# A new order of TensorE's work in a four-layer fp32 transformer kernel: attentions in a fixed sequence, chain steps ranked first, loads in TensorE's order

## What was changed

`TURNS` fixes the sequence of the 16 attentions: in each round phases 0, 1, 2 and 4, each for both batches. An attention's first scores also wait until all but four heads of what came before are transposed. `rank` used to prefer steps outside the attentions, then the lower batch; now it prefers the kinds in `CHAINS`, then attention steps together with all steps of phases 4 and 5, then the rest. `HELD` goes from 6 banks to 4. `FIRST` moves the assumed earliest times, gives the rotary table's step (`rot`) one of 40, and has a row of its own, `SECOND`, for the batches after the first. SyncE's list now follows TensorE's order instead of one written by hand, and the first loads of `w_ckv`, `w_1` and `w_2` wait until `w_o` has landed. The steps and their instructions stay the same.

```diff
--- before.py
+++ after.py
@@ -262,18 +262,25 @@
 
 
 
-FIRST = {"ctxT": 2.5, "stats": 3.5, "kproj": 6.0, "vproj": 8.0, "qproj": 11.0, "out": 13.0, "ff1": 14.0, "qk": 25.0, "halves": 25.0}
+FIRST = {"ctxT": 6.0, "stats": 8.0, "kproj": 8.5, "vproj": 11.0, "qproj": 14.0, "out": 22.0, "ff1": 40.0, "qk": 40.0, "ckv": 40.0,
+         "rot": 40.0, "halves": 40.0}
+SECOND = {"ctxT": 15.0, "stats": 16.0}
 TO_VECTOR, TO_MATRIX, TABLE = .28, .15, 1.3
 
 
 ATT = {"values": 0, "probsT": 1, "again": 1, "flipped": 1, "scores": 2}
 
-
-SLACK, HELD = .04, 6
+TURNS = [at for b in range(0, B, SLOTS) for at in ((0, b), (0, b + 1), (1, b), (1, b + 1), (2, b), (2, b + 1), (4, b), (4, b + 1))]
+
+
+SLACK, HELD = .04, 4
+
+CHAINS = {"hT", "mscores", "mprobsT", "mvalues", "mctxT", "mgate", "cq", "stackT", "again", "out"}
 
 
 def rank(st):
-    return (st[0] in ATT, st[2], ATT.get(st[0], 3))
+
+    return (0 if st[0] in CHAINS else 1 if st[0] in ATT or st[1] in (5, 4) else 2, ATT.get(st[0], 3), st[2])
 
 
 def urgency(st):
@@ -306,7 +313,7 @@
         return TO_VECTOR if pe and to != "PE" else TO_MATRIX if to == "PE" and not pe else .06
 
     def ready(st, to):
-        t = FIRST.get(st[0], 0.0) if st[2] < SLOTS else 0.0
+        t = (SECOND if st[2] else FIRST).get(st[0], 0.0) if st[2] < SLOTS else 0.0
         for other, part, later in needs(st):
             e = end(other, part)
             if e is None:
@@ -336,7 +343,7 @@
             st = steps[at]
             kind, p, _, i = st
             what = PHASES.get(p)
-            if kind == "scores" and i == 0 and heads and heads[-1][3] != H - 1:
+            if kind == "scores" and i == 0 and (len(heads) % H or TURNS[len(heads) // H] != (p, b)):
                 continue
             if kind == "scores" and i and heads[-1] != (kind, p, b, i - 1):
                 continue
@@ -348,6 +355,8 @@
                 n0 = head.get(("scores", p, b, i))
                 if n0 != turn["probsT"] or turn["values"] < (n0 + 3 - PTS) // 4 + 1:
                     continue
+            if kind == "scores" and len(heads) % H == 0 and turn["probsT"] < len(heads) - 4:
+                continue
             if kind == "scores" and sum(1 for h, g in zip(holder, gone) if g is None and h[0][0] in ("scores", "probs", "flipped")) + TOGETHER[what] > HELD:
                 continue
             if kind == "values" and head.get(("scores", p, b, 4 * i)) != 4 * turn["values"]:
@@ -820,44 +829,43 @@
             sp.dma_start(pos_raw[:, :], pos_in.partition_broadcast(P).rearrange("p a t -> p (a t)")).then_inc(pos_loaded, 16)
             sp.dma_start(iota[:, :], consts["iota"]).then_inc(pos_loaded, 16)
             sp.dma_start(rot_tab[:, :, :], by_k(consts["rot"])).then_inc(rot_tab_loaded, 16)
+            sp.wait_ge(wo_loaded, 16)
             sp.dma_start(w_ckv[:, :], l1["ckv_w"]).then_inc(ckv_loaded, 16)
             load_ff(0)
 
-            for r in range(ROUNDS):
-                b, c = SLOTS * r, SLOTS * r + 1
-                last = r == ROUNDS - 1
-
-                wait_filled(sp, ("qproj", 0, c, 3))
-                wait_filled(sp, ("vproj", 0, c, 3))
-                load_kvq(3)
-                wait_filled(sp, ("out", 0, c, 0))
-                load_o(3)
-                wait_filled(sp, ("ff2", 6, c, 0))
-                load_mlp()
-                wait_filled(sp, ("down", 5, c, 0))
-                load_ff(3)
-                if not last:
-                    wait_filled(sp, ("qproj", 4, c, 3))
-                    wait_filled(sp, ("vproj", 4, c, 3))
-                    load_kvq(0)
-                    wait_filled(sp, ("hT", 10, b, 0))
+            def last_of(*steps):
+                return max(steps, key=matrix_order.index)
+
+
+            for step in matrix_order:
+                kind, phase, b, i = step
+                s, more, two = b % SLOTS, b + SLOTS < B, range(b - b % SLOTS, b - b % SLOTS + SLOTS)
+                if kind in ("qproj", "vproj") and (phase == 0 or more) and step == last_of(
+                        *((k, phase, c, 3) for c in two for k in ("qproj", "vproj"))):
+                    wait_filled(sp, step)
+                    load_kvq(3 if phase == 0 else 0)
+                elif kind == "out" and phase in (0, 4) and (phase == 0 or more) and step == last_of(
+                        *((kind, phase, c, 3) for c in two)):
+                    wait_filled(sp, (kind, phase, b, 0))
+                    load_o(3 if phase == 0 else 0)
+                elif kind == "ff2" and phase == 6 and step == last_of(*((kind, 6, c, 3) for c in two)):
+                    wait_filled(sp, (kind, phase, b, 0))
+                    load_mlp()
+                elif kind == "down" and step == last_of(*((kind, 5, c, 3) for c in two)):
+                    wait_filled(sp, (kind, phase, b, 0))
+                    load_ff(3)
+                elif kind == "hT" and phase == 10 and more:
+                    wait_filled(sp, step)
                     load_ctx(b + SLOTS)
                     load_masks(b + SLOTS)
-                store(b)
-                if not last:
-                    sp.wait_ge(stored[0], 16 * (r + 1))
-                    load_x(b + SLOTS)
-                    wait_filled(sp, ("out", 4, c, 0))
-                    load_o(0)
-                    wait_filled(sp, ("hT", 10, c, 0))
-                    load_ctx(c + SLOTS)
-                    load_masks(c + SLOTS)
-                    wait_filled(sp, ("ff2", 10, c, 0))
-                    load_ff(0)
-                store(c)
-                if not last:
-                    sp.wait_ge(stored[1], 16 * (r + 1))
-                    load_x(c + SLOTS)
+                elif kind == "ff2" and phase == 10 and i == 3:
+                    if more and step == last_of(*((kind, 10, c, 3) for c in two)):
+                        wait_filled(sp, (kind, phase, b, 0))
+                        load_ff(0)
+                    store(b)
+                    if more:
+                        sp.wait_ge(stored[s], 16 * (b // SLOTS + 1))
+                        load_x(b + SLOTS)
 
             for s in range(SLOTS):
                 sp.wait_ge(stored[s], 16 * ROUNDS)
```

## The computation

```python
# layers 0 and 3
q = layernorm(x, ln_q_g, ln_q_b) @ Wq * scale            # 256 -> 16 heads of 64
k, v = jnp.split(media @ Wkv, 2, axis=-1)                # 128 -> 2 * 1024
sim = jnp.einsum('bhid,bhjd->bhij', q, k)
sim = jnp.where(media_mask[:, None, None, :], sim, neg_inf)
out = jnp.einsum('bhij,bhjd->bhid', jax.nn.softmax(sim, axis=-1), v)
x = x + jnp.tanh(attn_gate) * (out @ Wo)
h = layernorm(x, ln_ff_g, ln_ff_b)
x = x + jnp.tanh(ff_gate) * (jax.nn.gelu(h @ W1, approximate=False) @ W2)
# layer 1
x = rms_norm(hidden_states, ln_in_w)
mixed = jnp.where(vm, x @ v_qkv, x @ l_qkv)
q, k = apply_rotary(q, k, position_ids, l)
ctx = sdpa(q, k, v, causal=True)
hidden_states = residual + jnp.where(vm, ctx @ v_dense, ctx @ l_dense)
cctx = sdpa(cq, ck, cv, causal=False)
hidden_states = hidden_states + cctx @ cdense_w
v_out = jax.nn.silu(mi @ v_gate) * (mi @ v_up) @ v_down
l_out = jax.nn.silu(mi @ l_gate) * (mi @ l_up) @ l_down
hidden_states = hidden_states + jnp.where(vm, v_out, l_out)
# layer 2
memory_proj = jnp.einsum('bme,de->bmd', memory, W_mem)
attn = jax.nn.softmax(hidden_states @ memory_proj^T / sqrt(D), axis=-1)
gate = jax.nn.sigmoid(jnp.concatenate([hidden_states, memory_context], axis=-1) @ W_gate + b_gate)
fused = rmsnorm(hidden_states + gate * memory_context, norm_w)
```

## Baseline

| what | value |
|---|---|
| median of 3 runs | 1045.13 us (1043.48 to 1046.08) |
| profiled execution | 1044.83 us; its span in the trace 1042.9 us |
| TensorE matmul (PE) busy | 941.3 us, 90% |
| TensorE weight load (PEld) busy | 705.2 us, 68% (overlaps PE) |
| VectorE (DVE) busy | 505.6 us, 48% |
| ScalarE (ACT) busy | 433.0 us, 42% |
| mean granted TensorE clock | 0.941 |
| DMA | 37.69 MB, mean 36 GB/s |

### Its profile

The page is one execution under the profiler, slowest core; times in us unless marked ns, Lnnn a source line. Parts: engine busy times, 40 slices in busy tenths (PEclk is TensorE's granted clock), DMA queues, the critical chain, the costliest instruction groups (busy, mean ns, idle before and its releaser), DMA issues.

```text
span 1042.9 us, 16740 instructions
## 1 busy us (share of the span) xinstructions
PE 941.3 (90%) x6224; PEld 705.2 (68%) x6224; DVE 505.6 (48%) x1867; ACT 433.0 (42%) x1077; POOL 39.0 (4%) x60
## 2 busy tenths in 40 slices
PE   0998989989899799799898899999989979988986
PEld 0766767666677587578677686776557758766865
DVE  0269552656441452674474376445644145257531
ACT  0466543232313443564666463333231253266631
POOL 3000000000000000000000100000000000000000
PEclk9999999996899899989899999999697999998999
DMA  9220001400000002020012200140000000110000
GB/s 325 69 82 1 1 1 41 163 3 1 1 1 1 1 1 81 1 82 12 21 46 99 84 8 1 41 163 2 1 2 1 1 1 1 44 38 1 1 11 11
DMA packets 23248, 37.69 MB, mean 36 GB/s; under 512 B 2401, under 2 KB 17329, under 8 KB 23169
## 3 DMA queue, kind: packets, MB, share of 16 engines
q1 hardware_dynamic: 20656, 29.97, 8.6%
q0 software_dynamic: 912, 3.51, 0.9%
q10 hardware_dynamic: 1600, 3.15, 0.9%
HBM read 35.57 MB, written 1.05 MB: 35 GB/s over the span
## 4 chain that ended last, share of the span: by engine, by line
PE 78%; DVE 8%; issue 7%; ACT 3%; DMA 3%; SPq 1%; POOL 0%; POOLq 0%; ACTq 0%; DVEq 0%
PE bank L993 32%; PE bank L1007 16%; PE bank L898 7%; PE bank L982 5%; PE bank L943 4%; PE bank L1016 4%; PE bank L970 4%; PE bank L922 3%; DVE masked L1451 2%; DMA rot_tab<-const_rot 2%; ACT probs L1268 1%; DVE probs L1469 1%; DMA out<-x 1%; DVE stats L1351 1%; ACT probsT L1286 1%
## 5 line engine op out<-in xcount | busy, mean ns | idle before, releaser
L1268 ACT ACTIVATE probs<-masked,negmax 128x256 f32<-128x256 f32 x256 | 127.0, 498 | 46.0 <-DVE negmax L1451 32.8
L1451 DVE CUSTOM_DVE_ANT_0 masked<-bank,media 128x256 f32<-128x256 f32 x256 | 95.1, 420 | 50.7 <-PE bank L898 38.3
L993 PE MATMUL bank<-hT,w_gu 128*128 128x256 f32 (+1 forms) x384 | 86.9, 388 | 0.1
L1469 DVE TENSOR_SCALAR probs<-probs,rsum 128x256 f32<-128x256 f32 x256 | 81.8, 362 | 4.6
L943 PE MATMUL bank<-ident,probs 128*128 128x128 f32 x512 | 69.0, 279 | 14.2 <-DVE probs L1469 11.8
L993 PEld LDWEIGHTS bank<-hT,w_gu 128*128 128x128 f32 (+1 forms) x384 | 69.9, 184 | 16.3 <-issue 2.0
L1286 ACT ACTIVATE probsT<-bank 128x512 f32<-128x512 f32 (+1 forms) x128 | 60.2, 550 | 48.9 <-PE bank L922 27.4
L1177 ACT ACTIVATE probsT<-bank 128x512 f32<-128x512 f32 x88 | 48.9, 590 | 75.2 <-PE bank L943 75.0
L943 PEld LDWEIGHTS bank<-ident,probs 128*128 128x128 f32 x512 | 57.4, 142 | 29.0 <-issue 24.2
L898 PE MATMUL bank<-kT,qT 64*128 64x256 f32 x512 | 68.3, 393 | 1.0 <-ACT probsT L1177 0.8
L993 PE MATMUL bank<-hT,w_q 128*128 128x256 f32 x256 | 67.1, 419 | 2.2 <-ACT hT L1208 2.2
(11 more groups left out here) (158 smaller groups left out, 1423.6 us busy)
## 6 DMA issues: line engine op xcount, KB each, us to landing
w<-L_W SPq DMA_DIRECT2D x8, 1024.0 KB, 7.8
w_kv<-L_Wkv SPq DMA_DIRECT2D x6, 512.0 KB, 4.6
w_q<-L_Wq SPq DMA_DIRECT2D x3, 1024.0 KB, 7.2
w_o<-L_Wo SPq DMA_DIRECT2D x3, 1024.0 KB, 5.6
w_gu<-L_v_gate SPq DMA_DIRECT2D x2, 688.0 KB, 4.2
w_gu<-L_l_gate SPq DMA_DIRECT2D x2, 688.0 KB, 5.5
w_gu<-L_v_up SPq DMA_DIRECT2D x2, 688.0 KB, 6.7
w_gu<-L_l_up SPq DMA_DIRECT2D x2, 688.0 KB, 9.1
```

What stands on the lines that cost most here:

```text
L993: last = mm(bank_of(key)[0:rows, cols], stationary, moving, start=(n == 0), stop=(n == len(terms) - 1))
L1268: last = nc.scalar.activation(probs[:, m % PROBS, t, :], masked[:, m % MASKED, t, :], ACT.Exp, bias=negmax[:, m % SMALL, t:t + 1], scale=-1.0,
L1451: last = nc.vector.tensor_tensor_reduce(out=less, in0=bank_of(step)[:, t * T:t * T + cols], in1=mask, scale=1.0, scalar=BIG, op0=ALU.add, ...
L1469: last = ts(p_t, p_t, rsum[:, m % SMALL, t:t + 1], None, ALU.mult)
```

## Timing with the edit

The edit saved 3.6% of the run time.

The changed kernel takes 1006.01 us in the median of 4 runs (1003.44 to 1009.87), against 1044.31 us for the kernel before (4 runs; the 1045.13 us above is the median of three of them): a ratio of 0.9639, 95% interval 0.9596 to 0.9681. The profiled execution took 1003.44 us.

The account below looks back on a forecast made before the run. TensorE was taken to bound the kernel, so only its idle time and lowered-clock time could be won. The sum was 1045 - 10 - 10 - 7 = 1018 us, between 990 and 1042.

Parts of the forecast that it names:

- the start: First 27 us: moving the rotary table's step behind 40 us lets transposes and projections start earlier, winning 10 of 11.7 us.
- the waits inside: TensorE's waits for normalized activations (19.9 us) and probabilities (11.8 us): chain steps first, dense filler during attentions, win 10 us.
- the clock: Narrow attention heads, clock 0.73 in 275:300 and 0.51 in 740:760: dense steps spread among them bring back about 7 us.
- Holding back the feed-forward weights: At the start: leaves the loads of the projections' weights and x more of the bandwidth, which ran at 326 GB/s.
- The rival: At 16 attention entries: four banks and draining make TensorE wait 2.7 us each, 43 us, giving 1076 us; slower 0.11.

## Review

### Why the prediction was right, and which of its steps were not

**The main cause.** The prediction's direction and time held, 1018 us forecast with a range of 990 to 1042 and 1006.0 us measured. That the sum came so near is in part luck: its three terms were 10 us for the start, 10 us for the waits inside and 7 us for the clock, and about 0, 16 and 22 us came, so that one miss made good the other. The gain is the work of the new rank: put into the kernel before alone, with six banks, the old earliest times and the old loads, it gives 1003.3 us, a ratio of 0.9602 (0.9572 to 0.9632), against 0.9639 for the whole change. Within the rank it hangs on the term that takes the dense steps of phases 4 and 5 (layer 1's MLP, layer 3's attention block; which of the two it needs was not tried) beside the attention steps and ahead of all other dense steps: without that term the same kernel takes 1051.1 us, a ratio of 1.0087 (1.0056 to 1.0118). Chain kinds first, alone, gave 0.9995 (0.9964 to 1.0027), and with attention steps ahead of dense steps as well, the lower batch first, 0.9951 (0.9914 to 0.9988).

All this shows in the two stretches behind the narrow attentions, 325 to 550 us and from 800 us on. There TensorE stood idle for 42.5 us before, 12.4 us with the rank alone, 48.3 us with the rank without the term, and 17.9 us with the whole change. TensorE's waits for normalized activations there, 17.4 us before, are 0.2 us with the rank alone and none with the whole change. The orders that `schedule()` gives show why. In the old one a batch went through the MLP, layer 2 and the queries of layer 3 before the MLP of the other, and when the later batch came to its normalization for layer 3 only attention steps were left to lie under it; in the new one the gate and up steps of the later batch lie between the steps of the first batch's layer 2, and most of the later batch's own key and value projections of layer 3 are kept until just ahead of that normalization. Without the term those waits nearly go too (3.7 us), but waits for the next round's context, the MLP's activations and probabilities come in their place.

**The start, 10 us forecast: nothing came.** The step said that without the wait of 11.7 us for the rotary table the projections would start as soon as weights and x land. The wait went and the first projection started at 19.69 us instead of 28.92 us, but then TensorE stood again, and idle time in the first 30 us was 30.00 - 4.18 = 25.8 us before and 30.00 - 4.45 = 25.6 us after. VectorE builds the rotary selection from position numbers, and that step stood in its order ahead of the first statistics: VectorE sat 9.41 us until the iota load landed and worked on the statistics only at 27.43 us, so TensorE had its first normalized tile at 30.36 us (32.41 us before). Moving the position step back as well brought that tile at 23.35 us and the time to 998.8 us. ScalarE's order holds the start too: it stood 14.53 us for the gates' load before it copied the first transposed context, and it is this copy that TensorE's wait of 12.6 us ahead of its first projection ends on; moving the step was not tried. Holding back the feed-forward weights, the other half of the step, did not bring the loads in sooner either: from issue to landing the query weights took 8.7 us before and 8.8 us after, the output weights 14.7 and 14.6 us. The failed step is that I took a wait off one engine and did not look for the next engine's wait on the same group of loads.

**The waits inside, 10 us forecast out of 31.7: the right term, too small, and with a loss that was not in the sum.** The step was that short chain steps first, with dense steps kept as filler, take a third of the waits for normalized activations (19.9 us) and for probabilities (11.8 us). Behind the first 30 us TensorE's idle time fell by 75.8 - 59.6 = 16.2 us. The waits for normalized activations there went almost wholly, from 19.9 us to 8.6 - 6.9 + 1.7 = 3.4 us, both forms of the normalization counted; those for probabilities only from 11.8 to 8.3 us. The two stretches of the later layers gained 24.6 us, and the narrow self- and cross-attentions lost 32.2 - 17.7 = 14.5 us. A part of that loss is that the same windows now hold more of the narrow work (1447 and 1316 matmuls against 1371 and 1254); the rest was not taken apart.

**The clock, 7 us forecast: about 22 us came, mostly from another place, and the rank alone is as fast without it.** The step was that dense steps spread among the narrow heads bring the clock back there. Busy time times the missing part of the clock, stretch by stretch, gives 59 us before and 37 us after. I had looked for it among the narrow heads (150 to 325 and 650 to 800), where it was 38 us before and is still 33 us after. In the two stretches of the later layers it went from 19 to 2 us. There the clock had fallen behind waits, six times in all: after the 5.8 us wait at 436 to 442 us it was 0.70 and 0.62 up to 450 us, with TensorE busy through all of the last 5 us. So that wait was worth more than its length, 8.4 us instead of 5.8. The Trainium skill says under "TensorE: Matmul & The Clock Gate", Part 1, that the default state is the throttled one and that activity releases it; those rows agree, but the 0.51 of the kernel before in 740:760, with TensorE busy for 20.00 of 20 us, is not explained by it.

With the rank alone the later layers gained as much (19 to 4 us), but the narrow heads lost it again (38 to 53 us), so that the lost clock stayed at 57 us in all and the gain was idle time, 101.6 to 68.8 us, and 8 us of busy time that the clock does not explain. With four banks as well the lost clock is 33 us. So the order of the rank did not raise the clock among the narrow heads; only with the four banks beside it did the clock rise there.

**The rival, 1076 us through four banks: they cost time in the old order, less than feared and in other waits, and none that can be measured with the rank.** The rival had every attention's entry wait for probabilities. Four banks alone, in the old order, cost 1.4% (1.0105 to 1.0174) and 16.0 us of idle time, but the wait for probabilities stayed (11.8 to 11.6 us); those for transposed probabilities (2.5 to 9.2 us) and for normalized activations (19.9 to 27.5 us, both forms) grew. With the new rank six and four banks took 1003.3 and 1000.1 us, with overlapping intervals: 10.5 us more idle time, and a mean clock of 0.961 instead of 0.939.

**What moved nothing.** The rank and four banks with the early rotary step and the old loads took 1000.1 us, so the late rotary table, the loads in TensorE's order, the new earliest times, the wait of each attention for the one before it and the fixed sequence brought nothing together that can be measured. The sequence of the attentions was the same before.

**What stays open.** The term for phases 4 and 5 was not tried without the rest of the new rank, the batch as last tie among it, so it is shown as needed and not as enough. Which displaced step costs how much without it was not taken apart: the runs show the waits spread over activations, probabilities and the next round's context.

### What to carry to other kernels

Where two independent batches share one busy engine, look at which of their dense steps are still left when one comes to a chain. In this kernel a priority that moved the order at that place was worth far more than the work on the start or fewer held buffers, and leaving out one term of it turned 4% faster into 1% slower. Read the waits stage by stage, and count with each long wait of TensorE the time at the lowered clock behind it, where the trace shows one. Before a wait at the start is put into the sum, follow every engine of that chain in its own order: the next one may stand at a load of the same group.

### What the hardware showed that was not expected

A long wait lowered the clock for the work after it: 5.8 us of waiting, then 0.70 and 0.62 in the stretches 440:445 and 445:450, and 1.00 after them. Among the narrow heads the clock fell with no long wait in sight: in the kernel before it was 0.51 in 740:760 with TensorE busy for 20.00 of 20 us, and the order of steps moved it either way (in 650:800 0.86 before and after, 0.81 with the rank alone). With the new rank fewer held banks raised the mean clock while they lengthened the idle time (0.939 and 68.8 us against 0.961 and 79.3 us), and in the old order they did not raise it (0.941 against 0.934); why was not tried.
